# Scatter buffers doubled by parity, the residual added on TensorE, both normalisations moved from VectorE to ScalarE

## The diff under test

- The row buffers of the scatter (`xrow`) go from two to four, the places (`posu`) from one to two, and each of the two scatter semaphores becomes two; a pair uses the set of its parity, so its second norm waits for the scatter of the pair two before it.
- The residual is added in PSUM: eight matmuls of the identity with the rows of `h` start the accumulation groups of the output projection (`carried`). VectorE takes the statistics from PSUM, and ScalarE copies the sums to `h`; VectorE's four adds go away.
- Both norms (`row_norm`) become ScalarE activations with a scale and a bias for each row (`normalise`); VectorE makes the bias by one small operation.
- The loop over the middle turns is unrolled, and two tiles of the expert phase (`x_hi`, `x_lo`) come to lie in memory that the first phase uses.

```diff
-        scattered = [sem("scattered_first"), sem("scattered_second")]
+        scattered = [[sem(f"scattered_{k}_{par}") for par in ("even", "odd")] for k in ("first", "second")]
...
-            rows_s = sb(ctx, "rows_s", [128, 2 * G * ROWLEN])
-            xrow = rows_s[0:ROWS, :].rearrange("q (k g c) -> q k g c", k=2, g=G)
+            rows_s = sb(ctx, "rows_s", [128, 4 * G * ROWLEN])
+            xrow = rows_s[0:ROWS, :].rearrange("q (k g c) -> q k g c", k=4, g=G)
...
-                with eng.Fori(0, (PAIRS - 4) // 2) as n:
-                    body(2 * n + 3, 1, "FTKRO")
-                    body(2 * n + 4, 0, "FTKRO")
+                for i in range(3, PAIRS - 1):
+                    body(i, i % 2, "FTKRO")
...
# TensorE
+                            after(pe, tok_act, "h3", o)
+                            def carried(g):
+                                pe.matmul(ps[0:ROWS, O_BANKS[g // 2], (g % 2) * C:(g % 2 + 1) * C], ident[0:ROWS, 0:ROWS], hslot(o, g),
+                                          start=True, stop=False)
+
+                            for g in range(0, G, 2):
+                                carried(g)
                             after(pe, wkv_vec, "z", o)
                             for n, b in enumerate(O_BANKS):
                                 for g in (2 * n, 2 * n + 1):
+                                    if g % 2:
+                                        carried(g)
...
-                                    pe.matmul(dst, z[:, s, cols], wo_s[:, 0, :], start=True, stop=False)
+                                    pe.matmul(dst, z[:, s, cols], wo_s[:, 0, :], start=False, stop=False)
...
# ScalarE
+                    def normalise(p, dst, nw, vec, steps):
+
+                        after(act, vec, "nb", p)
+                        alone(act)
+                        for g in range(G):
+                            mm = act.activation(dst[:, g, :], hslot(p, g), ACT.Identity, scale=nw[:, 4, g:g + 1], bias=nw[:, 5, g:g + 1])
+                        mm.then_inc(steps.sem, 1)
...
+                        if O:
+                            for n, b in enumerate(O_BANKS):
+                                after(act, att_vec, f"stats{n}" if n < 3 else "stats", o)
+                                alone(act)
+                                act.activation(hslot(o, 2 * n, 2), ps[0:ROWS, b, 0:2 * C].rearrange("q (g c) -> q g c", g=2),
+                                               ACT.Copy).then_inc(att_act.sem, 1)
...
+                        if O:
+                            after(act, att_act, "h3", o)
+                            wait(act, scattered[0][par], 16 * G * (o // 2))
+                            normalise(o, xrow[:, 2 * par, :, HEAD:ROWLEN], nw2, att_vec, att_act)
...
-                            wait(act, scattered[1], 16 * G * o)
-                            act.activation(xrow[:, 1, :, HEAD:ROWLEN], xrow[:, 0, :, HEAD:ROWLEN], ACT.Copy).then_inc(att_act.sem, 1)
+                            wait(act, scattered[1][par], 16 * G * (o // 2))
+                            act.activation(xrow[:, 2 * par + 1, :, HEAD:ROWLEN], xrow[:, 2 * par, :, HEAD:ROWLEN], ACT.Copy).then_inc(att_act.sem, 1)
...
+                        if T:
+                            after(act, tok_act, "h3", t)
+                            normalise(t, xn, nw1, tok_vec, tok_act)
...
# VectorE
+                    def attended(p):
+                        def piece(g):
+                            if g % 2 == 0:
+                                after(dve, ao_pe, f"o{g // 2}", p)
+                            return ps[0:ROWS, O_BANKS[g // 2], (g % 2) * C:(g % 2 + 1) * C]
+                        return piece
...
-                        for g in range(G):
-                            mm = dve.tensor_scalar(dst[:, g, 0:C], hslot(p, g), mv[:, g, 0:1], nw[:, 4, g:g + 1],
-                                                   ALU.subtract, ALU.mult)
-                        mm.then_inc(steps.sem, 1)
...
+                        dve.scalar_tensor_tensor(nw[:, 5, :], mv[:, :, 0], -1.0, nw[:, 4, :], ALU.mult, ALU.mult).then_inc(steps.sem, 1)
...
-                    def add_attention(p):
-                        for n, b in enumerate(O_BANKS):
-                            after(dve, ao_pe, f"o{n}", p)
-                            dve.tensor_tensor(hslot(p, 2 * n, 2), ps[0:ROWS, b, 0:2 * C].rearrange("q (g c) -> q g c", g=2),
-                                              hslot(p, 2 * n, 2), ALU.add).then_inc(att_vec.sem, 1)
...
                         if O:
-                            add_attention(o)
-                        if O:
-                            after(dve, att_vec, "h3", o)
-                            row_stats(o, st2, mv2, nw2, att_vec)
+                            row_stats(o, attended(o), st2, mv2, nw2, att_vec)
                         if K:
                             mix("k", k)
+                        if O:
+                            row_scale(o, mv2, nw2, att_vec, att_act)
+                        if K:
                             mix("r", k)
...
                         if O:
-                            wait(dve, scattered[0], 16 * G * o)
-                            row_norm(o, xrow[:, 0, :, HEAD:ROWLEN], tails2, mv2, nw2, att_vec, att_act)
+                            row_tails(o, xrow[:, 2 * par, :, HEAD:ROWLEN], tails2, att_vec, att_act)
```

More of the change, by code:

```diff
@@ L51 @@
 WEIGHT, TOKEN = 0, 1
-CONSTS = 14
+CONSTS = 16
 TABLE_STEPS = 16
@@ L138, in audio_tower @@
         tok_pe = Steps(sem("tok_pe"), "mel0 mel1 h0 h1 h2 h3 xt0 xt1 xt2")
-        tok_act = Steps(sem("tok_act"), "log0 log1 h0 h1 h2 h3 lnv rstd xt0 xt1 xt2")
-        tok_vec = Steps(sem("tok_vec"), "stats aggr var n1 n2 rstd norm tails")
+        tok_act = Steps(sem("tok_act"), "log0 log1 h0 h1 h2 h3 lnv rstd norm xt0 xt1 xt2")
+        tok_vec = Steps(sem("tok_vec"), "stats aggr var n1 n2 rstd nb tails")
         mix_pool = Steps(sem("mix_pool"), "diff")
@@ L149, in audio_tower @@
         att_pe = Steps(sem("att_pe"), "xt0 xt1 xt2 rh0 rh1 rh2 score")
-        att_vec = Steps(sem("att_vec"), "h0 h1 h2 h3 stats aggr var n1 n2 rstd norm tails")
-        att_act = Steps(sem("att_act"), "lnv rstd xt0 xt1 xt2 copy rh0 rh1 rh2 ex")
+        att_vec = Steps(sem("att_vec"), "stats0 stats1 stats2 stats aggr var n1 n2 rstd nb tails")
+        att_act = Steps(sem("att_act"), "h0 h1 h2 h3 lnv rstd norm xt0 xt1 xt2 copy rh0 rh1 rh2 ex")
         w2_raw = sem("w2_raw")
@@ L164, in audio_tower @@
                        "sum rec w1 w2 ids carry pos pick slot posu")
-        x_hi, x_lo = (sb(top, f"x_{p}", [128, 2 * BLOCK], R32) for p in ("hi", "lo"))
         ids = [sb(top, f"ids{n}", [128, HALVES], U32) for n in range(2)]
@@ L233, in audio_tower @@
             mv1 = sb(ctx, "mv1", [ROWS, G, 2])
-            nw1 = sb(ctx, "nw1", [ROWS, 5, G])
+            nw1 = sb(ctx, "nw1", [ROWS, 6, G])
             st2 = sb(ctx, "st2", [ROWS, G, 6])
             mv2 = sb(ctx, "mv2", [ROWS, G, 2])
-            nw2 = sb(ctx, "nw2", [ROWS, 5, G])
+            nw2 = sb(ctx, "nw2", [ROWS, 6, G])
             rh = diff
@@ L250, in audio_tower @@
             posf = sb(ctx, "posf", [ROWS, 2, G])
-            posu = sb(ctx, "posu", [ROWS, 2, G], U32)
+            posu = [sb(ctx, f"posu{n}", [ROWS, 2, G], U32) for n in range(2)]
             tok_id = sb(ctx, "tok_id", [ROWS, G])
@@ L276, in audio_tower @@
             y_b2 = sb(ctx, "y_b2", [128, HALVES, C])
+            x_hi, x_lo = (sb(ctx, f"x_{p}", [128, 2 * BLOCK], R32) for p in ("hi", "lo"))
             MIX = {"v": 0, "k": 1, "r": 2}
@@ L356, in store_rows @@
                         wait(sp, rows_out, 16 * p)
-                        after(sp, att_vec, "h3", p)
+                        after(sp, att_act, "h3", p)
                         sp.dma_start(out_v[:, bass.ds(p * G, G), :], hslot(p, 0, G)).then_inc(rows_out, 16)
@@ L436, in _ @@
                     for k in range(2):
-                        sp.wait_ge(scattered[k], 16 * G * PAIRS)
+                        for par in range(2):
+                            sp.wait_ge(scattered[k][par], 16 * G * PAIRS // 2)
                     def fetch(j, n):
@@ L512, in body @@
                             if O:
-                                after(pe, att_vec, "h1", o)
+                                after(pe, att_act, "h1", o)
                             for s in range(2):
@@ L520, in body @@
                             if O:
-                                after(pe, att_vec, "h3", o)
+                                after(pe, att_act, "h3", o)
                                 after(pe, rt_vec, "pos", o - 1)
@@ L541, in body @@
                             after(pe, att_vec, "tails", o)
-                            transposes(xrow[:, 0, :, HEAD:ROWLEN], tails2, att_pe, (3, 4, 5))
+                            transposes(xrow[:, 2 * par, :, HEAD:ROWLEN], tails2, att_pe, (3, 4, 5))
                         if K:
@@ L705, in body @@
                         if T:
```

(84 more changed lines are left out.)

## The computation

```python
h = tok(x)                                   # DFT, power, mel filters, log, projection to 192
h = h + attn(layernorm(h))                   # mixes, k/v/r projections, wkv scan, gate, Wo
h = h + ffn(layernorm(h))                    # router, top 2 of 8, two matmuls per expert

def _layernorm(x, axis=-1, eps=1e-05):
    m = jnp.mean(x, axis=axis, keepdims=True)
    v = jnp.var(x, axis=axis, keepdims=True)
    return (x - m) / jnp.sqrt(v + eps)
```

## The kernel as it stood

| what | value |
|---|---|
| time, median of 3 runs | 1183.84 us (1183.8 to 1187.28) |
| profiled execution, its own time | 1178.7 us |
| its span in the trace | 1176.8 us, granted TensorE clock 0.876 |
| busy over the span | PE 960.9, DVE 860.6, ACT 618.2, POOL 448.7 us |
| busy from 340 to 380 us (a middle turn) | PE 35.72, DVE 37.16, ACT 23.52, POOL 10.19 us of 40 |
| busy from 540 to 580 us (the last turns) | PE 17.57, DVE 14.34, ACT 4.62, POOL 19.47 us of 40 |
| busy from 700 us to the end (experts) | PE 467.70, DVE 373.67, ACT 313.01 us of 476 |

### One profiled run, no edit

The page is one execution under the profiler, slowest core; times in us unless marked ns, Lnnn a source line. Parts: engine busy times, 40 slices in busy tenths (PEclk is TensorE's granted clock), DMA queues, the critical chain, the costliest instruction groups (busy, mean ns, idle before and its releaser), DMA issues.

```text
span 1176.8 us, 19402 instructions
## 1 busy us (share of the span) xinstructions
PE 960.9 (82%) x5532; PEld 796.8 (68%) x5532; DVE 860.6 (73%) x1838; ACT 618.2 (53%) x967; POOL 448.7 (38%) x350
## 2 busy tenths in 40 slices
PE   3976997879879787545503999999999999999996
PEld 1434563535445453425303999999999999999996
DVE  2388997878789795847162877777887887778775
ACT  2355662546363543421122666666666666666664
POOL 0000017161434435152462444444445444444444
PEclk8897978887888878656656999999999999999999
DMA  3000103030211202423236667777767767777750
GB/s 105 16 14 1 41 0 94 1 87 8 64 31 40 54 24 57 116 65 90 57 94 186 150 164 170 168 168 172 172 165 152 172 165 172 169 165 169 173 155 2
DMA packets 119682, 119.74 MB, mean 102 GB/s; under 512 B 47175, under 2 KB 98579, under 8 KB 119455
## 3 DMA queue, kind: packets, MB, share of 16 engines
q1 hardware_dynamic: 87135, 93.55, 28.0%
q0 software_dynamic: 32448, 25.01, 12.6%
HBM read 85.52 MB, written 34.31 MB: 102 GB/s over the span
## 4 chain that ended last, share of the span: by engine, by line
PE 52%; DVE 15%; issue 13%; POOL 10%; ACT 6%; DMA 3%; SPq 1%; POOLq 0%; DVEq 0%; ACTq 0%
PE ps L625 22%; PE ps L636 13%; POOL slots L826 9%; PE ps L643 8%; PE ps L466 3%; DMA slots<-rows_s,posu 3%; DVE wkv_cols L920 2%; DVE wkv_cols L927 1%; PE ps L603 1%; PE ps L604 1%; DVE late_cols L958 1%; DVE late_cols L954 1%; DVE st L880 1%; PE ps L532 1%; DVE idx L993 1%
## 5 line engine op out<-in xcount | busy, mean ns | idle before, releaser
L860 POOL DMA_INDIRECT out_rows<-yb,ids x140 | 225.7, 1612 | 298.7 <-DMA out_rows<-yb,ids 236.8
L826 POOL DMA_INDIRECT slots<-rows_s,posu x128 | 183.0, 1430 | 187.4 <-issue 187.4
L625 PE MATMUL ps<-x_hi,w_ahl 128*128 128x256 f32 x1260 | 224.3, 286 | 1.7 <-DVE x_lo L1175 1.6
L625 PEld LDWEIGHTS ps<-x_hi,w_ahl 128*128 128x128 f32 x1260 | 180.0, 191 | 3.3 <-ACT x_hi L774 2.0
L466 PE MATMUL ps<-mixed_cols,late_cols 128*128 128x500 f32 x336 | 158.2, 625 | 21.4 <-DVE mixed_cols L912 20.2
L636 PE MATMUL ps<-w_s,midt_hi 128*128 x840 | 164.9, 345 | 0.0
L636 PEld LDWEIGHTS ps<-w_s,midt_hi 128*128 128x128 f32 x840 | 144.2, 188 | 0.0
L794 ACT ACTIVATE y_lo<-ps,xb 128x192 f32<-128x192 f32 x140 | 59.0, 422 | 158.9 <-PE ps L643 158.9
L1210 DVE SCALAR_TENSOR_TENSOR midt_lo<-ps,midt_hi 128x512 fp32r<-128x512 f32 x210 | 138.1, 685 | 3.1 <-ACT midt_hi L804 0.9
L466 PEld LDWEIGHTS ps<-mixed_cols,late_cols 128*128 128x128 f32 x336 | 67.0, 206 | 104.1 <-issue 88.3
L804 ACT ACTIVATE midt_hi<-ps 128x512 fp32r<-128x512 f32 x210 | 124.0, 590 | 16.4 <-PE ps L625 16.3
(11 more groups left out here) (163 smaller groups left out, 1758.8 us busy)
## 6 DMA issues: line engine op xcount, KB each, us to landing
w_raw<-in_w1a SPq DMA_DIRECT2D x70, 384.0 KB
w_raw<-in_w1b SPq DMA_DIRECT2D x70, 384.0 KB
xb<-slots SPq DMA_DIRECT2D x70, 196.0 KB, 2.5
out_rows<-late_cols SPq DMA_DIRECT2D x8, 750.0 KB
w_s<-in_w SPq DMA_DIRECT2D x8, 576.0 KB, 6.3
xb<-slots SPq DMA_DIRECT2D x70, 64.0 KB, 2.2
late_cols<-in_x SPq DMA_DIRECT2D x9, 390.6 KB
out_rows<-yb,ids POOLq DMA_INDIRECT x140, 4.9
```

Source lines behind the costliest of these rows:

```text
L625: mm = pe.matmul(dst, w_part, x_part, start=(k == 0), stop=(k == 4))
L826: pool.indirect_dma_start(out=slots, out_offset=bass.IndirectOffsetOnAxis(posu[:, k, g:g + 1], 0), in_=xrow[:, k, g, :], in_offset=None, b ...
L860: pool.indirect_dma_start(out=out, out_offset=bass.IndirectOffsetOnAxis(ids[j % 2][:, q:q + 1], 0), in_=yb[j % 2][:, q, :], in_offset=None ...
```

## Timing with the edit

The kernel now needs 5.6% less time.

The changed kernel takes 1118.47 us (median of four runs, 1117.18 to 1120.8) against 1183.82 us before: the ratio is 0.9439, 95% interval 0.9423 to 0.9456. The predicted time was 1117 us, the range 1085 to 1152.

The account below looks back on a forecast made before the run. The prediction took TensorE to become the limit at some 55 us a middle turn. Five middle turns give 40 us, the last turns 24, unrolling 2 or 3: from 1177 to 1117 us, range 1085 to 1152.

Parts of the forecast that it names:

- The main cause: First phase, middle turns: the chain runs through the scatter before the next pair; two sets of buffers should remove that wait.
- The price of the wait: Middle turns: VectorE's bare wait for the scatter, 6.6 us a turn, perhaps 8 us with ScalarE's copy, should go.
- The last turns: Last two or three turns of the first phase: nothing else fills the wait, so 8 to 10 us each, 24 us.
- Moving the norms to ScalarE: Each turn: VectorE loses 9 us, ScalarE takes on 8 us and has room; counted as only 2 us a turn gained.
- the unrolling: Loop over the middle turns: unrolling it gives 2 or 3 us at the loop's ends.
- The relief itself: VectorE, each turn: loses sixteen normalising operations of about 0.44 us and four adds of 0.55 us, 9 us.
- The prediction's way to a slower kernel: ScalarE, in both norms, delays projections' evictions and TensorE by more than the 8 us saved: 1195 us; chance of slower 0.04.
- TensorE as the new limit: Middle turns: TensorE, busy 35.7 of 40 us, pays 3.2 us for eight matmuls and becomes the limit at some 55 us.

## Looking back

### Why the prediction was right

**The main cause is the second set of scatter buffers.** With it alone, beside the unrolled loop, the kernel took 1110.2 us, 65.4 us less than with the unrolled loop only (1175.6 us). With all other parts of the change and one set of buffers it took 1208.0 us, slower than the 1184 us of the kernel before. The prediction named this cause: the norm of a pair waited for the scatter of the pair before, which the trace had on the chain in every middle turn.

**The price of the wait was right.** The prediction took 6.6 us of VectorE's wait for a middle turn, and up to 8 us with that of ScalarE's copy for the second expert. The buffers took the middle turns from 63.6 us (unrolled loop only) to 56.2 us, 7.5 us each by the traces. From the kernel before to the changed kernel a middle turn went from 64.6 to 57.4 us.

**The last turns gave more than was counted.** The prediction had 8 us for the last turn with projections and 24 us for what follows, 32 us together. The last three turns, up to the last scatter, lost 43.3 us (208.9 to 165.6); the buffers alone gave 36.2 us of it (208.8 with the unrolled loop only, 172.6 with the buffers). The prediction's reason fits: with few stages left there was less work to fill the time in which a scatter ran. In the kernel before, from 417 us on, VectorE waited 23.8 us for three scatters, up to 10.4 us for one, against 6.6 us in the middle turns, and ScalarE's copy waited another 15.6 us.

**Moving the norms to ScalarE had the wrong sign.** The prediction took the exchange between VectorE and ScalarE, norms and residual together, as a gain of 2 us a turn. Everything but the buffers and the unrolling cost 8.2 us in all instead (1110.2 to 1118.5 us), and the norms are what cost. With both norms put back on VectorE the kernel took 1100.9 us, 17.5 us less than the changed kernel, and with the first norm alone put back 1098.3 us, 20 us less. The prediction did say that ScalarE's in-order part ahead of the gate lengthens, but set that off against the relief as if ScalarE's room (busy 23.5 of 40 us) would carry most of it; this is the term that it had wrong, in sign too. What counts is where in ScalarE's order the work stands. The eight activations of the first norm (3.6 us) stand ahead of the sigmoid and of the logarithm and exponential that give the reciprocal for the gated product. The chain that ended last runs through these activations in the first three turns that have them (at 28, 63 and 102 us) and in two later ones (at 326 and 383 us). VectorE's wait for the reciprocal grew from 7.5 us in five waits to 28.7 us in seven (100 to 460 us), and is 6.3 us in six with the first norm on VectorE. In the first turns the second gated product came 9.1 us later than in the kernel before (168.7 against 159.6 us), a loss that the prediction had not counted at all; with the first norm back on VectorE it came at 161.5 us.

The relief itself was also read too high. The prediction priced sixteen normalising operations at 0.44 us, the mean duration of one of the second norm, and four adds at 0.55 us, 9 us a turn. These operations overlap, and by busy time over count they cost VectorE 0.37 us for the second norm, 0.30 us for the first and 0.49 us for an add, 7.3 us a turn; measured over eight pairs it lost 7.2 us each (860.6 to 802.9 us). ScalarE took on 8.8 us a pair (618.2 to 688.4 us), where 8 us were expected.

The prediction's way to a slower kernel was that ScalarE, in the middle of both norms, holds back the projections' evictions. ScalarE's order did cost time, but through the reciprocal and the first norm, and 20 us of 1118 us where the buffers gave 65 us.

The Trainium skill, "Perfetto Trace Analysis", section "Optimizing Scalar/DVE Operations", says that where VectorE is saturated, moving some work to ScalarE may make sense. By that rule both moved norms could have paid, since with the buffers alone VectorE was busy 213.3 of 224.6 us in four middle turns; for the first norm the measurement says the opposite (20 us lost), and for the second the runs do not tell (2.6 us, with intervals that overlap).

**TensorE as the new limit was half right.** The prediction saw it at 55 us a turn. The row that it names does not give that: 35.7 of 40 us over a turn of 63.6 us would be 56.8 us, and 60 us with the 3.2 us of the new matmuls. Over the four whole turns TensorE was busy 208.3 of 258.3 us, 52.1 us a turn, and with 3.2 us that is 55 us. A middle turn of the changed kernel took 57.4 us, held up by ScalarE's stretch; with the first norm back on VectorE it took 53.0 us, and TensorE was busy 202.0 of the 211.8 us of four turns. The eight identity matmuls paid for themselves: taking the four adds from VectorE in this way, with both norms on VectorE, brought 9.3 us by the medians (1110.2 to 1100.9 us).

**The sum was right by compensation.** Against the prediction's 40 us for five middle turns, 24 us for the last ones and 2 to 3 us for the unrolling, the traces give 28.5 us in four middle turns and 43.3 us in the last three, and the first turns took 9.1 us back. That the sum came within 2 us of the measured time is luck to this extent: the loss by the first norm, 20 us, hid that the rest of the change was worth more than was counted. With the first norm left on VectorE the kernel took 1098.3 us.

**What stays open:** how much the unrolling gives. It was 8.7 us by the medians and 2.7 us between the profiled executions; both are small beside the buffers. It is also open what part of the gain came by TensorE's clock. The granted clock over the four middle turns, a mean of stretches at its two levels (1.2 and 2.4 GHz), was 0.82 in the kernel before and with the unrolled loop only, 0.87 with the buffers and 0.91 with the residual on TensorE as well. With the buffers alone VectorE was busy 95% of those turns, so that the clock is not what made them as short as they are; for the 9.3 us of the residual no run tells the two apart.

### What to carry to other kernels

Where a chain of waits runs through the DMA of the iteration before, a second set of the buffers that it reads is worth the wait that stays bare, which the row of the wait gives (6.6 us a turn there, 7.5 us measured), and more in the last turns, where nothing else fills the time. Work that is moved to an engine with room must be priced where it lands in that engine's order: 3.6 us a pair ahead of a stretch that another engine waits for cost 20 us in all. When several changes come as one, run the strongest alone: here it was quicker than the whole.

### What the runs showed of the hardware

VectorE and GpSimd held each other up where both worked on SBUF tiles. In the timeline of the changed kernel the last operation of the gated product (1500 elements in each partition) takes 4.09 us where GpSimd's subtraction began just ahead of it, and 1.72 us where it was itself the first; then GpSimd's operation takes 4.18 instead of 2.74 us:

```profile
168.50 2.74 POOL L869 TENSOR_TENSOR late_cols<-mixed_cols 128x1500 f32<-128x1500 f32 x1 [51.83 <-PE ps L585]
168.73 4.09 DVE L1002 SCALAR_TENSOR_TENSOR late_cols<-late_cols,wkv_cols 128x1500 f32<-128x1500 f32 x1
...
398.51 1.72 DVE L1002 SCALAR_TENSOR_TENSOR late_cols<-late_cols,wkv_cols 128x1500 f32<-128x1500 f32 x1
398.60 4.18 POOL L869 TENSOR_TENSOR late_cols<-mixed_cols 128x1500 f32<-128x1500 f32 x1 [11.14 <-PE ps L585]
```

The Trainium skill, "SBUF — State Buffer", section "Who interferes with whom", says that a VectorE instruction with two SBUF inputs and a GpSimd instruction that reads SBUF exclude each other, and that the one that starts second waits until the first is done. The trace agrees: 168.73 + 4.09 - 1.72 = 171.10 us is when VectorE would have begun to work, and GpSimd ended at 171.24 us. In the other order 398.60 + 4.18 - 2.74 = 400.04 us, and VectorE ended at 400.23 us.
